# Score and maximum matmuls of an attention kernel: paired across the two row halves of TensorE, with two accumulator banks fixed for the network

### What does this kernel compute?

```python
qkv = xn @ w_qkv + b_qkv                       # 256 -> 768, 16 heads of 16
scores = einsum('bhid,bhjd->bhij', q, k) / 4
scores = where(j >= i, scores, -inf)
s = softmax(scores) @ v  -> (b, s, 256) @ w_out + b_out
h = concat([xn, -xn])
h = relu(s0 * (h @ W0)) * 2                    # W0: 512 x 1024, entries +1 or -1
h = relu(s1 * (h @ W1)) * 2                    # W1: 1024 x 1024
g = silu(s2 * (h @ W2))                        # W2: 1024 x 256
out = x + s * g
```

### What does the change do?

A pair of equal kind (two scores, or two maxima, both halves) becomes two single entries of the order, S with a half and M with the other half: "SM", and at the next turn "MS", where the maximum takes half 0 and the score half 1. Only where one kind is not available are two of the same kind taken ("SS", "MM"). Each single matmul claims one bank, and waits for its own bank only. Two of the seven banks are kept for the network and five for scores, maxima and the rest. Values go on, once begun, while more than two steps wait instead of more than one; the network is planned one matmul pair at a time instead of two; some of the plan's durations differ, and the plan follows each half of the array on its own. The readers on ScalarE and VectorE follow the same order, one bank at a time.

```diff
@@ -613,14 +613,14 @@
     STREAM, STREAM_V = 2200.0, 2360.0
     PAIR = 0.1177
     ENTER = {"R": 0.2, "V": 0.11, "W": 0.2}
-    SEEN, FREED = 0.28, 0.18
-    EXP, MAX, MASKED_MAX = (1430.0, 0.119), (960.0, 0.065), (960.0, 0.2)
-
-    WAITING, LEFT = 4, 1
+    SEEN, FREED = 0.21, 0.27
+    EXP, MAX, MASKED_MAX = (1430.0, 0.119), (960.0, 0.065), (960.0, 0.085)
+
+    WAITING, LEFT = 4, 2
     SWAP = 0.45
-    SLACK, QUANTUM = 60, 2
+    SLACK, QUANTUM = 60, 1
     AHEAD = 2
...
@@ -652,9 +656,16 @@
         self.clock[engine] = start + rate[1] + columns / rate[0]
         return self.clock[engine] + self.FREED
+    def places(self, kind):
+        return range(F_BANKS) if kind == "f" else range(F_BANKS, BANKS)
+
+    def free(self, kind, count):
+
+        return sorted(self.release[n] for n in self.places(kind))[count - 1]
+
     def take(self, key, kind):
-        bank = min(range(BANKS), key=lambda n: self.release[n])
+        bank = min(self.places(kind), key=lambda n: self.release[n])
         self.clock["PE"] = max(self.clock["PE"], self.release[bank])
         self.release[bank] = float("inf")
         self.counts[kind] += 1
...
@@ -664,8 +675,21 @@
     def enter(self, mode):
         if self.mode != mode:
-            self.clock["PE"] += self.ENTER[mode]
+            self.whole(self.ENTER[mode])
             self.mode = mode
+
+    def whole(self, duration):
+
+        self.begun = max(self.begun, self.clock["PE"], *self.tile)
+        self.clock["PE"] = self.begun + duration
+        self.tile = [self.clock["PE"]] * HALVES
+
+    def on_tile(self, half, duration):
+
+        self.begun = max(self.begun, self.tile[half], self.clock["PE"])
+        self.tile[half] = self.begun + duration
+        self.clock["PE"] = max(self.begun, min(self.tile))
+        return self.tile[half]
     def end_span(self):
         if self.span:
...
@@ -737,56 +761,59 @@
         kind, k, q, total = self.uses[self.use]
         if self.done > 0:
             return self.swap_at if 2 * self.done == total else 0.0
-        start = sorted(self.release)[F_BANKS - 1]
+        start = self.free("f", F_BANKS)
         if kind != "L0" and q == 0:
             start = max(start, self.split_at[self.needed[kind, k] - 1])
         return start
     def scores_from(self):
-        t = self.scores // 2
+        t = self.scores // GH
         if t == TOTAL or t >= self.products + P_SLOTS:
             return float("inf")
         g, s = divmod(t, STEPS)
         return self.rows_at.get((g, self.steps[s][0]), float("inf"))
     def maxima_from(self):
-        if self.maxima == GROUPS * len(self.units):
+        if self.maxima == HALVES * GROUPS * len(self.units):
             return float("inf")
-        t = self.scores // 2 + self.AHEAD if self.scores else float("inf")
-        return 0.0 if max_step(self.maxima // 2) <= t else float("inf")
+        t = self.scores // GH + self.AHEAD if self.scores else float("inf")
+        return 0.0 if self.maxima % HALVES or max_step(self.maxima // 4) <= t else float("inf")
     def products_from(self):
         t = self.products
-        return max(self.probs_at[t], self.copied) if t < self.scores // 2 else float("inf")
+        return max(self.probs_at[t], self.copied) if t < self.scores // GH else float("inf")
     def take_scores(self):
-        t, pair = divmod(self.scores, 2)
+
+        t, h = divmod(self.scores, GH)
         g, s = divmod(t, STEPS)
         c, kb, cols, _, _ = self.steps[s]
-        at = self.emit("S", g, s, pair)
-        taken = [self.take((at, half), "exp") for half in range(HALVES)]
-        self.clock["PE"] += cols / self.STREAM
-        for bank in taken:
-            self.release[bank] = self.reads("ACT", self.clock["PE"], self.EXP, cols)
+        pair, half = divmod(h, HALVES)
+        at = self.emit("S", g, s, pair, half)
+        bank = self.take((at, 0), "exp")
+        done = self.on_tile(half, cols / self.STREAM)
+        self.release[bank] = self.reads("ACT", done, self.EXP, cols)
         self.scores += 1
-        if pair == 1:
-            self.probs_at[t] = self.release[taken[1]]
+        if h == GH - 1:
+            self.probs_at[t] = self.release[bank]
             if kb < TT * (c + 1):
                 self.emit("mask", g, s)
                 self.clock["POOL"] = max(self.clock["POOL"], self.probs_at[t]) + 0.64
                 self.probs_at[t] = self.clock["POOL"] + 0.1
     def take_maxima(self):
-        n, u = divmod(self.maxima, len(self.units))
+
+        unit, second = divmod(self.maxima, HALVES)
+        n, u = divmod(unit, len(self.units))
         pair, ib, kc, k0 = self.units[u]
         cols = CHUNK - k0 % CHUNK
-        at = self.emit("M", n, u)
-        taken = [self.take((at, half), "ring") for half in range(HALVES)]
-        self.clock["PE"] += cols / self.STREAM
-        for bank in taken:
-            self.release[bank] = self.reads("DVE", self.clock["PE"], self.MASKED_MAX if kc == ib // TT else self.MAX, cols)
+        at = self.emit("M", n, u, 1 - second)
+        bank = self.take((at, 0), "ring")
+        done = self.on_tile(1 - second, cols / self.STREAM)
+        masked = kc == ib // TT
+        self.release[bank] = self.reads("DVE", done, self.MASKED_MAX if masked else self.MAX, cols) + 0.14 * masked
         self.maxima += 1
-        if u + 1 == len(self.units) or self.units[u + 1][1] // TT != ib // TT:
+        if second and (u + 1 == len(self.units) or self.units[u + 1][1] // TT != ib // TT):
             self.emit("neg", n, ib // TT)
             self.clock["DVE"] += 0.25
             self.turns.append((n, ib // TT, self.clock["DVE"] + 0.2))
...
@@ -852,30 +879,44 @@
         self.use += 1
         self.done = 0
+    def rows_from(self, now):
+
+        scores, maxima = self.scores_from(), self.maxima_from()
+        at = self.free("ring", HALVES)
+        if self.scores % HALVES:
+
+            return "SM", at
+        if scores <= now and maxima <= now:
+            return "SM", at
+        if scores <= now:
+            return "SS", at
+        if maxima <= now:
+            return "MM", at
+        return None, max(min(scores, maxima), at)
+
     def choose(self):
         now = self.clock["PE"]
-        rows = min(self.scores_from(), self.maxima_from()) <= now
-        pair = sorted(self.release)[1]
+        rows, at = self.rows_from(now)
         behind = self.network_behind()
         network = self.network_from() <= now and behind > -self.SLACK
         products = self.products_from() <= now
-        waiting = self.scores // 2 - self.products
+        waiting = self.scores // GH - self.products
         if products and (waiting >= self.WAITING or self.mode == "V" and waiting > self.LEFT):
             return "V"
         if network and behind > 0:
             return "F"
-        if rows and pair <= now:
-            return "R"
+        if rows and at <= now:
+            return rows
         if network:
             return "F"
-        if products and not (rows and pair <= now + 0.3):
+        if products and not (rows and at <= now + 0.3):
             return "V"
         return None
     def wait(self):
         now = self.clock["PE"]
-        pair = sorted(self.release)[1]
+        pair = self.free("ring", HALVES)
         coming = [max(at, pair) for at in (self.scores_from(), self.maxima_from())]
         coming += [self.products_from(), self.network_from()] + [at for _, _, at in self.turns]
         if self.network_behind() <= -self.SLACK:
...
@@ -901,15 +942,14 @@
             if (kind == "V") != (self.mode == "V"):
                 self.whole_array()
             self.enter("V" if kind == "V" else "R")
-            if kind == "R":
-                scores = self.scores_from() <= self.clock["PE"]
-                if scores and self.maxima_from() <= self.clock["PE"]:
-                    ahead = max_step(self.maxima // 2) - self.scores // 2
-                    scores = ahead >= self.AHEAD or ahead > -2 and self.clock["ACT"] <= self.clock["DVE"]
-                if scores:
-                    self.take_scores()
-                else:
-                    self.take_maxima()
+            if kind in ("SM", "SS", "MM"):
+
+                mid = self.scores % HALVES
+                for what in ("MS" if kind == "SM" and mid else kind[::-1] if kind == "MM" else kind):
+                    if what == "S":
+                        self.take_scores()
+                    else:
+                        self.take_maxima()
             elif kind == "V":
                 self.take_products()
             else:
...
@@ -1280,30 +1318,26 @@
             for place, (what, *arg) in enumerate(order):
                 if what == "S":
-                    g, s, pair = arg
+                    g, s, pair, half = arg
                     c, kb, cols, _, _ = steps[s]
-                    if pair == 0 and s == last_step[c] + 1 - TT * (CPB - c):
+                    if pair == 0 and half == 0 and s == last_step[c] + 1 - TT * (CPB - c):
```

(69 more changed lines are left out.)

### What does the profiler show before the change?

How to read it: one execution, slowest core, us unless ns; L and a number is a source line. 1 busy time by engine, 2 the same in 40 slices (tenths; PEclk the granted TensorE clock), 3 DMA queues, 4 the chain that set the end, 5 groups by cost and what they waited for, 6 DMA issues and landing times.

```text
span 2387.5 us, 63409 instructions
## 1 busy us (share of the span) xinstructions
PE 2277.2 (95%) x23760; PEld 1558.8 (65%) x23760; DVE 1796.4 (75%) x4516; ACT 1541.1 (65%) x3199; POOL 913.9 (38%) x1080
## 2 busy tenths in 40 slices
PE   7998999999999999999999999999999999999985
PEld 6887666666666666666666666666666666666652
DVE  7766778777778777777877778787877777877732
ACT  5662666766667666666667666666666666676652
POOL 1004424342334435343443544253434434344433
PEclk9999999999999999999999999999999999999997
DMA  8983102121111213121211212131212112122222
GB/s 302 363 322 127 46 20 55 32 55 38 40 42 50 74 52 86 31 82 51 73 57 46 84 47 79 45 93 39 76 49 83 50 46 83 49 80 74 73 82 63
DMA packets 157854, 193.46 MB, mean 81 GB/s; under 512 B 65277, under 2 KB 102077, under 8 KB 157561
## 3 DMA queue, kind: packets, MB, share of 16 engines
q1 hardware_dynamic: 156600, 189.41, 26.2%
q10 hardware_dynamic: 960, 0.00, 0.0%
HBM read 112.13 MB, written 76.14 MB: 79 GB/s over the span
## 4 chain that ended last, share of the span: by engine, by line
PE 83%; DVE 5%; ACT 3%; DMA 3%; issue 3%; POOL 2%; SPq 1%; POOLq 0%; ACTq 0%; DVEq 0%
PE b_ps L1358 25%; PE b_pv_ps L1324 20%; PE b_ps L1292 13%; PE b_ps L1304 13%; PE b_ps L1354 5%; PE b_ps L1379 3%; DMA a_xs<-L_attn_x 2%; ACT b_probs L1414 2%; DVE b_part_max L1472 2%; PE a_qk_ps L291 2%; DVE b_ps L1469 1%; POOL b_u_lo L1228 1%; ACT b_u L1445 1%; PE a_v_ps L301 1%; DVE a_qk_parts L435 1%
## 5 line engine op out<-in xcount | busy, mean ns | idle before, releaser
L1414 ACT ACTIVATE b_probs<-b_ps 128x512 f32<-128x512 f32 (+3 forms) x2560 | 1203.1, 539 | 630.2 <-PE b_ps L1292 622.1
L1472 DVE TENSOR_REDUCE b_part_max<-b_ps 128x1 f32<-128x512 f32 x1536 | 961.4, 682 | 255.4 <-PE b_ps L1304 247.2
L1469 DVE CUSTOM_DVE_ANT_0 b_ps<-b_ps,k_mask 128x512 f32<-128x512 f32 (+3 forms) x1024 | 476.9, 520 | 172.7 <-PE b_ps L1304 169.0
L1324 PE MATMUL b_pv_ps<-b_probs,k_vst 128*32 128x512 f32 (+3 forms) x5120 | 568.6, 540 | 1.3 <-POOL b_probs L1195 0.8
L1292 PE MATMUL b_ps<-k_qst,k_kst 50*128 50x512 f32 (+3 forms) x2560 | 528.0, 406 | 31.7 <-ACT b_probs L1414 9.2
L1358 PE MATMUL b_ps<-b_u_hi,k_w 64*128 64x256 f32 x4096 | 551.0, 283 | 3.4 <-POOL b_u_lo L1228 1.3
L1358 PE MATMUL b_ps<-b_u_lo,k_w 64*128 64x256 f32 x4096 | 539.0, 277 | 0.0
L1304 PE MATMUL b_ps<-k_kst,k_qst 48*128 48x512 f32 (+3 forms) x2560 | 513.8, 399 | 20.5 <-ACT b_probs L1414 8.7
L1358 PEld LDWEIGHTS b_ps<-b_u_hi,k_w 64*128 64x128 f32 x4096 | 429.7, 187 | 28.2 <-DVE b_part_max L1472 8.1
L1358 PEld LDWEIGHTS b_ps<-b_u_lo,k_w 64*128 64x128 f32 x4096 | 429.5, 187 | 13.7
L1292 PEld LDWEIGHTS b_ps<-k_qst,k_kst 50*128 50x128 f32 x2560 | 260.5, 186 | 241.2 <-ACT b_probs L1414 82.9
(11 more groups left out here) (105 smaller groups left out, 1905.3 us busy)
## 6 DMA issues: line engine op xcount, KB each, us to landing
qk_parts<-a_qk_parts SPq DMA_DIRECT2D x64, 512.0 KB, 3.8
k_kst<-qk_parts SPq DMA_DIRECT2D x384, 64.0 KB, 2.3
k_qst<-qk_parts SPq DMA_DIRECT2D x384, 64.0 KB, 2.2
a_xs<-L_attn_x SPq DMA_DIRECT2D x16, 512.0 KB, 5.9
xn_T<-a_xT SPq DMA_DIRECT2D x16, 512.0 KB, 5.2
v_plain<-a_v_out SPq DMA_DIRECT2D x16, 512.0 KB, 5.2
k_xf<-xn_T SPq DMA_DIRECT2D x32, 256.0 KB, 3.5
b_v_in<-v_plain SPq DMA_DIRECT2D x64, 128.0 KB, 2.6
```

The source lines that it names most:

```text
L1324: mm = pe.matmul(pv_ps[h * VW:(h + 1) * VW, 0:cols], vst[:, kb // TT, kb % TT, h, :], probs[:, s % P_SLOTS, h, 0:cols], start=start, stop= ...
L1414: act.activation(probs[:, s % P_SLOTS, h, 0:cols], ps[:, banks[place, half][0], 0:cols], ACT.Exp, scale=HD ** -0.5).then_inc(exp_done, 1)
L1469: dve.tensor_tensor_reduce(src, src, mask[:, 0:CHUNK - k0 % CHUNK], 1.0, -3.0e38, ALU.add, ALU.max, dst).then_inc(ring_read, 1)
L1472: dve.tensor_reduce(dst, src, AX_X, ALU.max).then_inc(ring_read, 1)
```

### How long did it take before?

| | before |
|---|---|
| median of 3 runs | 2391.61 us (2390.63 to 2393.33) |
| profiled execution, its own time | 2389.22 us |
| span of the profile | 2387.5 us |
| TensorE matmul (PE) busy | 2277.2 us, 95% |
| TensorE weight load (PEld) busy | 1558.8 us, 65% |
| VectorE (DVE) busy | 1796.4 us, 75% |
| ScalarE (ACT) busy | 1541.1 us, 65% |
| GpSimd (POOL) busy | 913.9 us, 38% |
| TensorE clock granted, mean | 0.981 |

### What did the forecast say?

The prediction took TensorE to set the pace, with neither reader full. Waiting 25 us plus switches 16 us, less 20 us for unequal widths, gave 21 us off 2391.6: about 2370 us, range 2325 to 2412.

### What happened to the run time?

Faster: a run takes 2.9% less time than it did.

| | before | after |
|---|---|---|
| median | 2391.12 us | 2321.31 us |
| lowest, highest (4 runs each) | 2385.72, 2393.33 | 2318.31, 2323.85 |
| ratio to before, 95% interval | | 0.9711 (0.9691 to 0.9731) |
| span of the profile | 2387.5 us | 2322.1 us |

The change takes 70 us off, 2.9%.

What follows compares the result with a forecast made beforehand.

Steps and rivals of the forecast that it cites:

- TensorE sets the pace and its waits for a bank are the gain: Second function, 300 to 2300 us: TensorE 95% busy, score and maximum matmuls wait 20.5 and 17.9 us; 25 us should go.
- Fewer switches to values: Ways into and out of value work on TensorE: 60 fewer switches at 0.26 us, 16 us saved.
- Unequal widths: Diagonal scores and maxima: narrow beside wide costs 0.08 us in some 1,150 pairs, 92 us unhidden, counted as 20 us.
- The slower end of the prediction: Unequal widths cost half of 92 us and the network, tied to two banks, waits for ScalarE: about 2417 us; slower 0.30.
- Fixed banks cost nothing: Banks kept for the network: perhaps no cost, since the row work then has five of its own.

### Why was the prediction too small?

The main cause of the 70 us (2391 to 2321 us) is the pairing itself: one score beside one maximum, so that two banks filled together go to two readers instead of one. With everything else new but pairs of equal kind the kernel took 2355.64 us against 2387.04 of the kernel before, 36 us short of the full change; that is the pairing by itself. With mixed pairs, each matmul claiming its own bank and the plan following each half, but banks shared and the plan's numbers as before, it took 2341.11 against 2388.62, 47.5 us less; what single claims would bring without mixed pairs was not tried. The other 22 us are the two banks kept for the network together with the new numbers of the plan: sharing the banks again gave back 27 us, the old numbers 24, and either one added to the mixed pairs alone changed nothing measurable.

- **TensorE sets the pace and its waits for a bank are the gain: right, and mis-sized.** This is the step that failed. The prediction took 25 us of waiting to go, from 20.5 and 17.9 us in the idle column of the score and the maximum matmuls, and with 20 us for unequal widths against it the pairing was worth 5 us in its sum; measured, it was worth 36 to 47.5. The idle column goes by modelled ends: a matmul of 0.23 us is shown as 0.40 us long, so most waits of up to some 0.2 us are covered. By starts, neither half of the array streamed for 341 us of a middle stretch of 1842 us, and after the change for 211 us of the same work (290 and 170 us if the matmuls are taken to stream 2.2 columns per ns and not 2.4; the difference stays). 111 of these 130 us lie between row and network matmuls, and nearly all of them went with the mixed pairs: with banks shared and the plan's old numbers the silence is already down to some 220 us. The busy share, 95% before and 96% after, says nothing of it.
- **Where the silence lay.** The prediction spoke of waits in general. They sat in stretches without network work, in which TensorE has only rows and values and runs at the pace of one reader: 115 such stretches of over 3 us, 752 us in all, 216 us of them silent. After the change there are 60, 230 us, 48 silent. With mixed pairs, shared banks and the old numbers there are still 122 with 586 us, and 114 us silent: mixing mainly makes the stretches work. Banks of the network's own added to that leave 80 with 306 us, the new numbers added instead leave 82 with 377 us: each makes the stretches fewer, without a gain in time that could be measured. Why a network use starts late with shared banks was not tried by itself; that it needs two banks free at once, of which a row pair may take both first, is my reading of the plan.
- **Fewer switches to values, 16 us: wrong in number.** The prediction expected 60 fewer bursts of value work, each with a way in and a way out. There are 795 ways in or out instead of 820 in the stretch, some 12 bursts fewer, and the silence around them fell by 13 us. With mixed pairs, shared banks and the old numbers there are 710, which is 55 bursts fewer, so part of the 47.5 us can be of this kind. Yet with only the old numbers put back into the full change there are 700, and it is 24 us slower than the full change.
- **Unequal widths, 20 us of cost: right kind, somewhat low.** Streaming all 512 columns everywhere cost 55 us in the kernel before and 25 us in the kernel after, so about 31 us of this cost, give or take 8, is already in the changed kernel. The slower end of the prediction, 2417 us, took half of 92 us for the widths and was worked out wrongly: with 46 in place of 20 the sum 25 + 16 - 46 gives about 2397 us, and a wait of the network for its two banks, which would have had to bring the rest, had no term. It did not come about, because the widths cost less and the waits that went were far more than 25 us. Narrow work is partly won back since the halves slide: a network matmul started 0.06 us after a score of 128 columns, while the other half had 0.23 us of a maximum to do. The Trainium skill, "TensorEngine Tiling (Array Packing)", Tiling Modes, says that tiles run weight loads and matmuls independently of one another; the trace agrees in these starts. The time with only one half at work rose all the same, from 148 us to some 270 (310 if the halves are given by the order of the program).
- **Fixed banks cost nothing: right, and too cautious.** They are part of a gain of 22 us: with shared banks and everything else new the kernel took 2345.46 us against 2387.04 of the kernel before, which by the ratios (0.9822 and 0.9711) is 27 us more than with banks of the network's own.
- **The clock, of which the prediction said nothing.** In the middle of the kernel before the granted clock falls to the lower level, 1.2 GHz, ten times, for 20.5 us of lost time in the stretch from 300 us to 90 us before the end; in the kernel after three times and once more as that stretch ends, 9.9 us. Two windows of the kernel before (length, TensorE matmul, weight load, VectorE, ScalarE, GpSimd, granted clock, DMA):

```profile
996.00:1004.00 8.00, 7.41 (x53) 3.06 (x45) 5.17 (x25) 7.16 (x14) 3.54 (x5) 1.00 0.00 0
1004.00:1012.00 8.00, 8.00 (x78) 5.73 (x79) 5.30 (x11) 5.08 (x10) 2.46 (x3) 0.79 0.09 22
```

In the first TensorE works on 53 matmuls and starts none of the network, where there were 91 in the 8 us ahead of it; then the mean clock is 0.79 and a network pair takes 0.21 us instead of 0.12. Ahead of each of the ten falls neither half had streamed for 2.4 to 5.2 of 8 us, against 1.5 us on average in this kernel. So it seems that silence is paid for twice, and some 10 of the 70 us are of this kind. No run changed the silence alone to show it; it rests on one execution of each, and on the other kernels of this study: those that share banks lose 14 to 21 us there, those with banks of the network's own 3 to 10.

### What carries over to other kernels?

When several engines empty what one engine fills, fill for different readers at the same time: a pair of banks for one reader idles the other. The Trainium skill advises to use both ScalarE and VectorE to empty PSUM ("TensorEngine Tiling (Array Packing)", PSUM Bottleneck). Both did so before the change too; feeding them at the same time was worth 36 us here by itself. Size the idle time of a pipelined engine from one start to the next and not from a column that goes by modelled ends; here 38 us in the column stood for some 290 to 340. Ask for the stretches in which one kind of work is missing, since the waits sit there and the average hides them.

### What did the runs show of the hardware that was not expected?

- Matmuls on the two 64-row halves of the array start at the same time for different operands, banks and widths (1038.73 us both, 128 and 512 columns), and a third one starts 0.06 us later, when the half with 128 columns is through.
- Matmuls of the two halves need not start in the order of the program. In the kernel after, the first network matmul of a pair started ahead of the last one of the pair before it in 654 places, by up to 0.21 us; with pairs of equal kind and single claims in 398; in the kernel before, where a pair claims both banks ahead of its first matmul, in none.
- Streaming unread columns costs less than their length: 89 us of added columns (at 2.2 per ns) took 55 us in the kernel before.
- The granted clock fell to the lower level right behind a stretch in which TensorE was shown busy for 7.41 of 8 us, with 53 matmuls under way instead of 91.
